# Two score tiles and two maximum pairs between the third and fourth value tile of the unit ahead, denominators behind them

## The chip, the cores and the metric

The kernel runs on one core of a Trainium2 chip. The metric is the device time of one execution in microseconds (us), the median of three runs. Engines are named as in the profile: PE (TensorE matmuls), PEld (its weight loads), DVE (VectorE), ACT (ScalarE), POOL (GpSimd), SP (SyncE, which issues the DMAs).

## The reference

Two batches of 512 tokens with 128 features go through a cross attention with 16 heads of 64 and then through a feed-forward block with 16 gated experts. The latents (queries) are the normalised tokens; keys and values come from 154 context rows and from the 512 latents. What bears on the change is the attention:

```python
q = (lat @ Wq).reshape(b, q_len, HEADS, DIM_HEAD).transpose(0, 2, 1, 3)
kv_input = jnp.concatenate([x, lat], axis=1)
k = (kv_input @ Wk).reshape(b, f + q_len, HEADS, DIM_HEAD).transpose(0, 2, 1, 3)
v = (kv_input @ Wv).reshape(b, f + q_len, HEADS, DIM_HEAD).transpose(0, 2, 1, 3)
sim = jnp.einsum('bhqd,bhfd->bhqf', q * SCALE, k)
sim = sim - jax.lax.stop_gradient(jnp.max(sim, axis=-1, keepdims=True))
alphas = jax.nn.softmax(jnp.where(kv_mask, sim, -jnp.inf), axis=-1)
out = jnp.einsum('bhqf,bhfd->bhqd', alphas, v)
return out.transpose(0, 2, 1, 3).reshape(b, q_len, INNER) @ Wo
```

## The kernel before, in words

The attention is cut into 16 units, one for each pair of heads of each batch (units 0 to 7 are batch 0, 8 to 15 batch 1). A unit has 512 queries and 672 key columns, held as KT = 6 key tiles of 128 (one of them mostly context remainder). For each unit PE makes:

- eight *maximum pairs* (`max_scores`, L949 to L955): rough scores from the high parts alone, for 4 query tiles times 2 halves of the keys, two heads side by side in one psX tensor of two banks. DVE reduces each pair to row maxima (`maxima`, L642 to L650, one TENSOR_REDUCE a pair), joins the halves (`join`, L652, one small TENSOR_TENSOR from SBUF to SBUF), and PE turns them (`max_rows`, L963).
- six *score tiles* (`score_tile`, L970 to L981): 16 matmuls of 64 rows by 128 columns, keys across queries in three split products and the negated maxima, into psS[n % 2]. ACT takes the exponential of each tile (`exp_tile`, L415 to L420). Tile n waits until the exponential of tile n - 2 has left its bank (L972).
- six *value tiles* (`weigh_values`, L983 to L992): V times the exponentials, four matmuls of 128 rows by 64 columns each, summed over the tiles in `value_bank` = left[1], the first bank of psX[1].
- *denominators* (`denominators`, L994 to L1000): ones times the sum over tiles, which POOL makes from the exponentials (`sums`, L342 to L354: one TENSOR_TENSOR for tiles 0 and 1, four more for tiles 2 to 5), into `den_bank` = right[1], the second bank of psX[1]. DVE inverts them (`invert`, L626 to L634: transpose, reciprocal, transpose) and multiplies (`norm_out`, L636 to L640); then PE projects out.

psX has two tensors, psX[0] and psX[1], of two banks each. Maximum pair n of every unit goes to psX[n % 2], so odd pairs share banks with the values and denominators of the unit ahead, and PE waits for `on_done` (norm_out finished) before pair 1.

The work is staggered by hand. While PE is in `unit(u)` (L1022 to L1045) it makes, in this order: keys, values and queries of unit u + 1 or u (`project_k`, `project_v`, `project_q`), the output projection of u - 2, the turned maxima of u, value tiles 0 to 4 of u - 1, the denominators of u - 1, value tile 5 of u - 1, and then, in `score_tiles` (L1047 to L1079): pair 0 of u + 1, score tiles 0 and 1 of u, pair 1, score tile 2, pairs 2 and 3, tile 3, pair 4, tile 4, pair 5, tile 5, pairs 6 and 7. Value tiles are in the text "j0 to j5", score tiles "S0 to S5", pairs "max 0 to max 7", the exponentials "exp 0 to exp 5", the reductions "reduce 0 to reduce 7".

DVE runs for each unit, in order: `k_low`, `q_low`, `add_out`, `invert` and `norm_out` of u - 1, the eight reductions of u + 1, `join` (L665 to L684). In unit 1, in place of `add_out`, it makes batch 1's context with `context_turned` (L575 to L581: a scaling out of PSUM, a scaling, and two TENSOR_TENSORs with both inputs in SBUF, L580 and L581, the second behind a wait for the first). PE in unit 1 waits for its end (`kv_ready` of 4, L1055) just before max 0. POOL runs `sums` of units 0, then `expert_weights_low` (L356 to L361, "w_lo" in the trace), sums of unit 1, and so on.

Unit 0 has no value tiles ahead of its scores; the last unit has value tiles and denominators of unit 14 but no maximum pairs (`last_unit`, L1081). The experts follow behind it.

Of the kernel before, what the change touches and what calls it, by code (L numbers as in the profile page):

```python
# [14 lines left out]
P = 128  # L15
# [25 lines left out]
BIG = 1e30  # L41
STU = KT
LAST_SUMS = 4
COMB_AT = 10
WEIGH_AT = 14


def build(nc, ctx, xt, xT, cx, mask, maskT, lngb, wqkv, wo, gate_w, gate_b, w1, w3, w2, ws2, ident, sel, own, out):
# [144 lines left out]
    def h_tile(g):  # L193

        return h_kept[CHUNKS[g][1]] if kept(g) else hT[g % 3][:, :]

    def den_bank(u):

# [340 lines left out]
    def _(dve):  # L539
# [99 lines left out]
            dve.wait_ge(pv_done, u + 1)  # L639
            nc.vector.tensor_tensor(on[:, :], value_bank(u), rden[:, :], ALU.mult).then_inc(on_done, 1)  # L640

        def maxima(u, ns, joint=True):  # L642
            if joint:

                dve.wait_ge(joined, u)
            for n in ns:

                dve.wait_ge(sm_done, u * 2 * QT + n + 1)
                nc.vector.tensor_reduce(nm2[:, n // 2, n % 2, :], psX[n % 2][:, :].rearrange("p (h n) -> p h n", h=2)[:, :, 0:HALF],  # L649
                                        AX.X, ALU.max, negate=True).then_inc(max_done, 1)  # L650

        def join(u):  # L652
# [12 lines left out]
        def unit(u, par, pb=None, prev=True):  # L665
            other = 1 - par
            k_low(u + 1, other)
            q_low(u + 1, other)
            if pb is not None:
                add_out(u - 2, pb)  # L670
            elif prev:

                dve.wait_ge(pre_pe, 4)
                dve.wait_ge(kv_ready, 3)
                context_turned(1, right[0][:, 0:RW + P])
            if prev:
                invert(u - 1)
                norm_out(u - 1)
            else:

                dve.wait_ge(pre_pe, 3)
                latents_turned(1, left[1])
            maxima(u + 1, range(2 * QT))
            join(u + 1)  # L684

        def token_stats(b):
# [17 lines left out]
        dve.wait_ge(pool_normed, QT)  # L704
        stats_of(1, lat[1]).then_inc(var_ready, 1)
        k_low(0, 0)
        maxima(0, range(2), joint=False)
        deviations_inverted(1, 0, QT, 5).then_inc(rsd_ready, 1)
        maxima(0, range(2, 2 * QT), joint=False)
        dve.wait_ge(pre_pool, POOL_DONE)  # L710
        join(0)

# [144 lines left out]
    def _(pe):  # L857
# [88 lines left out]
                last = nc.tensor.matmul(psS[1][:, P * t:P * t + P], kvT[:, b, at:at + P], wv[:, :], start=True, stop=True)  # L946
            last.then_inc(v_done, 1)

        def max_scores(u, par, n):  # L949
            t, a = divmod(n, 2)  # L950
            for h in range(2):
                r = slice(DH * h, DH * h + DH)
                last = nc.tensor.matmul(psX[n % 2][:, 512 * h:512 * h + HALF], QH[par][r, P * t:P * t + P],  # L953
                                        KH[par][r, HALF * a:HALF * a + HALF], start=True, stop=True)
            last.then_inc(sm_done, 1)  # L955

        def next_max(u, par, ns):
            for n in ns:

                pe.wait_ge(max_done, u * 2 * QT + n - 1)  # L960
                max_scores(u, par, n)

        def max_rows(u):  # L963

# [52 lines left out]
            pe.wait_ge(on_done, u + 1)  # L1017
            nc.tensor.matmul(out_bank(u), wop[:, :], on[:, :], start=True, stop=True).then_inc(wo_done, 1)  # L1018

        FIRST_J, LAST_J = range(KT - 1), range(KT - 1, KT)  # L1020

        def unit(u, par, nb, vb, prev_out=True):  # L1022
            other = 1 - par

            pe.wait_ge(wq_low, u + 1)

            pe.wait_ge(exp_done, u * STU - 1)
            project_k(nb)

            pe.wait_ge(exp_done, u * STU)  # L1030
            project_v(u, vb)

            pe.wait_ge(max_done, u * 2 * QT + 2 * QT - 1)
            project_q(nb)
            if prev_out:
                project_out(u - 2)
            else:

                pe.wait_ge(con_normed, 1)
                turn_context(1, right[0])  # L1040
            max_rows(u)
            weigh_values(u - 1, other, FIRST_J)
            denominators(u - 1, other)
            weigh_values(u - 1, other, LAST_J)
            score_tiles(u, par, prev_out=prev_out)  # L1045

        def score_tiles(u, par, prev=True, prev_out=True):  # L1047
            other = 1 - par

            pe.wait_ge(q_lo, u + 2)  # L1050
            if prev_out:

                pe.wait_ge(acc_done, u - 1)
            elif prev:

                pe.wait_ge(kv_ready, 4)
            max_scores(u + 1, other, 0)

            pe.wait_ge(k_lo, u + 2)
            pe.wait_ge(rows_out, u + 1)  # L1060
            score_tile(u, par, 0)

            pe.wait_ge(v_out, u + 1)
            score_tile(u, par, 1)
            if prev:

                pe.wait_ge(on_done, u)
            else:

                pe.wait_ge(kv_ready, 3)  # L1070
            max_scores(u + 1, other, 1)
            score_tile(u, par, 2)
            next_max(u + 1, other, (2, 3))
            score_tile(u, par, 3)
            next_max(u + 1, other, (4,))
            score_tile(u, par, 4)
            next_max(u + 1, other, (5,))
            score_tile(u, par, 5)
            next_max(u + 1, other, (6, 7))  # L1079

        def last_unit():  # L1081

# [57 lines left out]

        pe.wait_ge(q_lo, 1)
        pe.wait_ge(k_hi, 1)
        max_scores(0, 0, 0)
        max_scores(0, 0, 1)
        project_v(0, 0)
        next_max(0, 0, (2, 3))

        pe.wait_ge(kv_low, 1)
        pe.wait_ge(k_lo, 1)
        pe.wait_ge(wq_low, 1)  # L1150
        project_k(0)
        next_max(0, 0, range(4, 2 * QT))

        pe.wait_ge(max_done, 2 * QT - 1)
        project_q(0)
# [3 lines left out]

        pe.wait_ge(pre_pool, POOL_DONE)  # L1160
        max_rows(0)
        score_tiles(0, 0, prev=False, prev_out=False)
        unit(1, 1, 0, 0, prev_out=False)
        for i in range(1, PAIRS // 2 - 1):
            unit(2 * i, 0, 0, 0)
# [87 lines left out]
```

## Time and profile before

| what | us |
|---|---|
| median of 3 runs | 376.23 (376.23 to 376.58) |
| the profiled execution, its own time | 377.92 |
| its span, first to last instruction | 376.2 |
| PE busy in the span | 351.3 (93%) |
| DVE busy | 257.5 (68%) |
| POOL busy | 214.0 (57%) |
| ACT busy | 177.5 (47%) |

The mean granted TensorE clock of the span is 0.995. The page gives the busy time of each engine. The chain of waits follows the work that ended last back to front; the timeline lists instructions with their start and length, and in brackets the idle time of the engine ahead of them with what ended it. Consecutive matmuls overlap in the timeline (each start is one step behind the last, and an end is modelled), so the pace of PE is read from start to start. The chain's pieces on PE lie some 0.16 us behind the timeline's starts.

### The profile page before, as it was taken

The page shows a single profiled execution, that of the slowest core. Times are in us where ns is not written, and L with a number is a line of the kernel's source. Part 1 is how long each engine was busy: PE and PEld are TensorE (multiplying, and loading weights), DVE is VectorE, ACT ScalarE, POOL GpSimd, SP SyncE. Part 2 cuts the span into 40 slices and gives each one's busy share as a digit, 9 for nine tenths or more (in the row PEclk, how much of TensorE's full clock was granted, in tenths as well). Part 3 has the DMA queues.
Part 4 walks back from the last instruction along what each step waited for, and adds up shares of the span by engine and source line. Part 5 has one row for each costly group of instructions (what it writes and reads, how often), then busy time and mean ns, then how long its engine had stood idle before and what let it go on. Part 6 is the DMA issues. An engine that isn't in the chain of part 4 may idle for free.

```text
span 376.2 us, 5741 instructions
## 1 busy us (share of the span) xinstructions
PE 351.3 (93%) x2105; PEld 212.9 (57%) x2105; DVE 257.5 (68%) x440; ACT 177.5 (47%) x224; POOL 214.0 (57%) x126
## 2 busy tenths in 40 slices
PE   0689999999999999999999999999999999799995
PEld 0367574747474747474747465656565554366551
DVE  5877885848484848484849494857576763578564
ACT  2247573727272727272737273636354654047320
POOL 3355979876676758584949494949493906100000
PEclk9999999999999999999999999999999999899999
DMA  6510000000000000000000000000000001500061
GB/s 174 174 34 16 7 16 14 17 28 2 28 2 28 2 28 5 24 9 21 9 21 12 19 16 14 16 14 14 2 14 2 7 2 50 186 2 0 32 205 49
DMA packets 13696, 12.32 MB, mean 33 GB/s; under 512 B 2260, under 2 KB 10952, under 8 KB 13672
## 3 DMA queue, kind: packets, MB, share of 16 engines
q1 hardware_dynamic: 13384, 11.92, 10.3%
q8 instruction: 17, 0.28, 0.3%
q10 hardware_dynamic: 288, 0.07, 0.1%
q14 instruction: 7, 0.06, 0.0%
HBM read 11.39 MB, written 0.59 MB: 32 GB/s over the span
## 4 chain that ended last, share of the span: by engine, by line
PE 82%; DVE 6%; ACT 5%; SPq 2%; DMA 2%; issue 1%; DVEq 0%
PE psS L979 21%; PE psX L989 21%; PE psX L953 6%; PE psS L946 6%; ACT PR L419 5%; PE psX L999 4%; PE psX L1018 3%; PE psS L923 3%; SPq L282 2%; PE psS L928 2%; PE psX L967 2%; DVE nm L649 2%; PE psX L910 1%; PE psS L989 1%; PE psX L912 1%
## 5 line engine op out<-in xcount | busy, mean ns | idle before, releaser
L353 POOL TENSOR_TENSOR SUM<-SUM,PR 128x1024 f32<-128x1024 f32 x62 | 147.2, 2374 | 5.8
L649 DVE TENSOR_REDUCE nm<-psX 128x2 f32<-128x672 f32 x128 | 104.6, 853 | 17.0 <-PE psX L953 15.8
L348 POOL TENSOR_TENSOR SUM<-PR 128x1024 f32<-128x1024 f32 x16 | 38.4, 2399 | 83.4 <-ACT PR L419 71.2
L989 PE MATMUL psX<-PR,V 128*64 128x512 f32 x360 | 83.2, 596 | 0.0
L419 ACT ACTIVATE PR<-psS,kbias 128x1024 f32<-128x1024 f32 x32 | 33.9, 1113 | 93.0 <-PE psS L979 92.9
L419 ACT ACTIVATE PR<-psS 128x1024 f32<-128x1024 f32 x64 | 65.5, 1027 | 12.5 <-PE psS L979 11.5
L629 DVE STREAM_TRANSPOSE dturn<-psX 128x512 f32<-128x512 f32 x15 | 10.8, 717 | 62.8 <-PE psX L999 62.8
L989 PEld LDWEIGHTS psX<-PR,V 128*64 128x64 f32 x360 | 24.6, 137 | 45.2 <-issue 45.2
L953 PE MATMUL psX<-KH,QH 64*128 64x336 f32 x256 | 41.5, 358 | 2.3 <-ACT KH L408 0.9
L979 PE MATMUL psS<-QH,KH 64*128 64x512 f32 x192 | 40.1, 413 | 2.2 <-ACT PR L419 0.2
L953 PEld LDWEIGHTS psX<-KH,QH 64*128 64x128 f32 x256 | 24.2, 186 | 27.0 <-issue 13.7
L979 PE MATMUL psS<-QR,KR 64*128 64x512 f32 x192 | 38.2, 391 | 0.0
L979 PE MATMUL psS<-QH,KL 64*128 64x512 f32 x192 | 38.1, 390 | 0.0
L979 PE MATMUL psS<-QL,KH 64*128 64x512 f32 x192 | 38.0, 390 | 0.0
L658 DVE TENSOR_TENSOR nmw<-nm 128x8 f32<-128x8 f32 x16 | 27.3, 1707 | 0.6
L522 ACT ACTIVATE sil<-psX 128x512 f32<-128x512 f32 (+1 forms) x18 | 10.7, 597 | 31.7 <-PE psX L912 31.7
L946 PE MATMUL psS<-wv,kvT 128*128 128x128 f32 x192 | 25.4, 285 | 0.0
L946 PEld LDWEIGHTS psS<-wv,kvT 128*128 128x128 f32 x192 | 24.6, 200 | 0.8 <-issue 0.8
L979 PEld LDWEIGHTS psS<-QH,KH 64*128 64x128 f32 x192 | 18.2, 184 | 10.5 <-ACT PR L419 8.1
L910 PE MATMUL psX<-x_hi,w_hi 128*128 128x512 f32 (+1 forms) x36 | 19.0, 527 | 2.8 <-DVE psS L801 2.5
L979 PEld LDWEIGHTS psS<-QR,KR 64*128 64x128 f32 x192 | 18.3, 184 | 4.0
L979 PEld LDWEIGHTS psS<-QH,KL 64*128 64x128 f32 x192 | 18.2, 184 | 4.0
(183 smaller groups left out, 483.5 us busy)
## 6 DMA issues: line engine op xcount, KB each, us to landing
PR<-comb_rows SPq DMA_DIRECT2D x32, 128.0 KB, 2.9
wqk<-in_wqkv SPq DMA_DIRECT2D x16, 128.0 KB, 2.0
wv<-in_wqkv SPq DMA_DIRECT2D x16, 64.0 KB, 1.8
wop<-in_wo SPq DMA_DIRECT2D x16, 64.0 KB, 1.7
w1s<-in_w SPq DMA_DIRECT2D x1, 544.0 KB, 5.1
w3s<-in_w SPq DMA_DIRECT2D x1, 544.0 KB, 7.8
x_tok<-in_xt SPq DMA_DIRECT2D x2, 256.0 KB, 3.5
acc<-in_xT SPq DMA_DIRECT2D x1, 512.0 KB, 8.4
```

What stands on the lines that cost most here:

```text
L348: nc.gpsimd.tensor_tensor(s[:, :, :], pr[:, 0], pr[:, 1], ALU.add).then_inc(sum_step if tiles > 2 else sum_done, 1)
L353: nc.gpsimd.tensor_tensor(s[:, :, :], s[:, :, :], pr[:, t], ALU.add)\
L419: nc.scalar.activation(PR[par][:, n, :, :].rearrange("p h s -> p (h s)"), psS[n % 2][:, :], ACT.Exp, scale=SCALE, **bias)\
L649: nc.vector.tensor_reduce(nm2[:, n // 2, n % 2, :], psX[n % 2][:, :].rearrange("p (h n) -> p h n", h=2)[:, :, 0:HALF], AX.X, ALU.max, nega ...
L658: nc.vector.tensor_tensor(nmw[:, :, :, 0], nm2[:, :, 0, :], nm2[:, :, 1, :], ALU.min).then_inc(joined, 1)
L910: nc.tensor.matmul(dst, w13_hi[:, k, cols], x2_hi[:, b, :], start=True, stop=False)
L923: nc.tensor.matmul(sum_bank(b), w2s[0:rows, c, :], h_tile(g)[0:rows, :], start=first, stop=last)\
L946: last = nc.tensor.matmul(psS[1][:, P * t:P * t + P], kvT[:, b, at:at + P], wv[:, :], start=True, stop=True)
L953: last = nc.tensor.matmul(psX[n % 2][:, 512 * h:512 * h + HALF], QH[par][r, P * t:P * t + P], KH[par][r, HALF * a:HALF * a + HALF], start= ...
L979: last = nc.tensor.matmul(psS[n % 2][:, 512 * h:512 * h + S], k[r, :], q[r, :], start=j == 0, stop=j == len(parts) - 1)
L989: last = nc.tensor.matmul(value_bank(u)[cols, :], V[par][:, j, cols], PR[par][:, j, h, :], start=j == 0, stop=j == KT - 1)
L999: last = nc.tensor.matmul(den_bank(u)[DH * h:DH * h + DH, :], ones[:, :], SUM[par][:, h, :], start=True, stop=True)
```

## The change

Behind value tile 2 of the unit ahead PE now makes max 0, S0, S1 and max 1 (`first_scores`), then the denominators, then value tiles 3 to 5, then max 2, S2, max 3, S3, max 4, S4, max 5, S5, max 6, max 7 (`other_scores`). Since the values occupy psX[1] meanwhile, maximum pairs 0, 1, 2, 4 and 6 go to psX[0] and 3, 5 and 7 to psX[1] (`MAX_HOME`); a pair waits for the reduction of the pair that had its home last. The wait for `on_done` now stands before max 3. On DVE, reduce 0 and reduce 1 stand before `invert` and `norm_out`, reduce 2 to 7 behind. The first unit's own pairs, made in the prologue, keep their homes. The last unit also has the split 3 + 3 of its value tiles around the denominators, without scores between.

```diff
--- before.py
+++ after.py
@@ -41,6 +41,8 @@
 BIG = 1e30
 STU = KT
 LAST_SUMS = 4
+
+MAX_HOME = (0, 0, 0, 1, 0, 1, 0, 1)
 COMB_AT = 10
 WEIGH_AT = 14
 
@@ -194,6 +196,15 @@
 
         return h_kept[CHUNKS[g][1]] if kept(g) else hT[g % 3][:, :]
 
+    def max_home(n, first):
+
+        return psX[n % 2 if first else MAX_HOME[n]]
+
+    def home_free(n, first):
+
+        older = [m for m in range(n) if max_home(m, first) is max_home(n, first)]
+        return older[-1] + 1 if older else 0
+
     def den_bank(u):
 
         return psS[0][:, 0:512] if isinstance(u, int) and u == UNITS - 1 else right[1]
@@ -639,14 +650,14 @@
             dve.wait_ge(pv_done, u + 1)
             nc.vector.tensor_tensor(on[:, :], value_bank(u), rden[:, :], ALU.mult).then_inc(on_done, 1)
 
-        def maxima(u, ns, joint=True):
+        def maxima(u, ns, joint=True, first=False):
             if joint:
 
                 dve.wait_ge(joined, u)
             for n in ns:
 
                 dve.wait_ge(sm_done, u * 2 * QT + n + 1)
-                nc.vector.tensor_reduce(nm2[:, n // 2, n % 2, :], psX[n % 2][:, :].rearrange("p (h n) -> p h n", h=2)[:, :, 0:HALF],
+                nc.vector.tensor_reduce(nm2[:, n // 2, n % 2, :], max_home(n, first)[:, :].rearrange("p (h n) -> p h n", h=2)[:, :, 0:HALF],
                                         AX.X, ALU.max, negate=True).then_inc(max_done, 1)
 
         def join(u):
@@ -674,13 +685,15 @@
                 dve.wait_ge(kv_ready, 3)
                 context_turned(1, right[0][:, 0:RW + P])
             if prev:
+                maxima(u + 1, range(2))
                 invert(u - 1)
                 norm_out(u - 1)
+                maxima(u + 1, range(2, 2 * QT), joint=False)
             else:
 
                 dve.wait_ge(pre_pe, 3)
                 latents_turned(1, left[1])
-            maxima(u + 1, range(2 * QT))
+                maxima(u + 1, range(2 * QT))
             join(u + 1)
 
         def token_stats(b):
...
@@ -946,19 +959,20 @@
                 last = nc.tensor.matmul(psS[1][:, P * t:P * t + P], kvT[:, b, at:at + P], wv[:, :], start=True, stop=True)
             last.then_inc(v_done, 1)
 
-        def max_scores(u, par, n):
+        def max_scores(u, par, n, first=False):
             t, a = divmod(n, 2)
             for h in range(2):
                 r = slice(DH * h, DH * h + DH)
-                last = nc.tensor.matmul(psX[n % 2][:, 512 * h:512 * h + HALF], QH[par][r, P * t:P * t + P],
+                last = nc.tensor.matmul(max_home(n, first)[:, 512 * h:512 * h + HALF], QH[par][r, P * t:P * t + P],
                                         KH[par][r, HALF * a:HALF * a + HALF], start=True, stop=True)
             last.then_inc(sm_done, 1)
 
-        def next_max(u, par, ns):
+        def next_max(u, par, ns, first=False):
             for n in ns:
-
-                pe.wait_ge(max_done, u * 2 * QT + n - 1)
-                max_scores(u, par, n)
+                if home_free(n, first):
+
+                    pe.wait_ge(max_done, u * 2 * QT + home_free(n, first))
+                max_scores(u, par, n, first)
 
         def max_rows(u):
 
@@ -1017,7 +1031,7 @@
             pe.wait_ge(on_done, u + 1)
             nc.tensor.matmul(out_bank(u), wop[:, :], on[:, :], start=True, stop=True).then_inc(wo_done, 1)
 
-        FIRST_J, LAST_J = range(KT - 1), range(KT - 1, KT)
+        FIRST_J, LAST_J = range(KT // 2), range(KT // 2, KT)
 
         def unit(u, par, nb, vb, prev_out=True):
             other = 1 - par
@@ -1040,11 +1054,12 @@
                 turn_context(1, right[0])
             max_rows(u)
             weigh_values(u - 1, other, FIRST_J)
+            first_scores(u, par, prev_out=prev_out)
             denominators(u - 1, other)
             weigh_values(u - 1, other, LAST_J)
-            score_tiles(u, par, prev_out=prev_out)
-
-        def score_tiles(u, par, prev=True, prev_out=True):
+            other_scores(u, par)
+
+        def first_scores(u, par, prev=True, prev_out=True):
             other = 1 - par
 
             pe.wait_ge(q_lo, u + 2)
@@ -1062,21 +1077,23 @@
 
             pe.wait_ge(v_out, u + 1)
             score_tile(u, par, 1)
+            next_max(u + 1, other, (1,))
+
+        def other_scores(u, par, prev=True):
+            other = 1 - par
+            next_max(u + 1, other, (2,))
+            score_tile(u, par, 2)
             if prev:
 
                 pe.wait_ge(on_done, u)
             else:
 
                 pe.wait_ge(kv_ready, 3)
-            max_scores(u + 1, other, 1)
-            score_tile(u, par, 2)
-            next_max(u + 1, other, (2, 3))
-            score_tile(u, par, 3)
-            next_max(u + 1, other, (4,))
-            score_tile(u, par, 4)
-            next_max(u + 1, other, (5,))
-            score_tile(u, par, 5)
-            next_max(u + 1, other, (6, 7))
+            max_scores(u + 1, other, 3)
+            for n in range(3, KT):
+                score_tile(u, par, n)
+                next_max(u + 1, other, (n + 1,))
+            next_max(u + 1, other, (KT + 1,))
 
         def last_unit():
 
...
```

Elsewhere the prologue's calls pass `first=True`, and unit 0 calls `first_scores` and `other_scores` one behind the other.

## Rows read from the trace of the kernel before

**Rows 1.** The page: an engine's busy time, share of the span, instructions.

```profile
PE 351.3 (93%) x2105; PEld 212.9 (57%) x2105; DVE 257.5 (68%) x440; ACT 177.5 (47%) x224; POOL 214.0 (57%) x126
```

**Rows 2.** Chain of waits, 183 to 202 us (start us, us, what).

```profile
193.17 0.86 PE psX L989 x4
194.02 0.35 PE psX L953 x2
...
195.35 1.12 ACT PR L419
...
201.71 0.35 PE psS L928
```

**Rows 3.** Waits, 60 to 290 us (us in total, times, longest).

```profile
PEld psS L979 <- ACT PR L419: 6.3, 13, 0.5
PEld psX L953 <- DVE nm L649: 6.3, 24, 0.3
```

**Rows 4.** Timeline of PE, 191.3 to 202.8 us.

```profile
196.05 0.33 PE L953 MATMUL psX<-KH,QH 64*128 64x336 f32 x2
...
196.85 0.40 PE L979 MATMUL psS<-QL,KH 64*128 64x512 f32 x2
...
197.31 0.41 PE L979 MATMUL psS<-QR,KR 64*128 64x512 f32 x2
...
198.54 0.42 PE L979 MATMUL psS<-QR,KR 64*128 64x512 f32 x2
...
199.31 0.40 PE L979 MATMUL psS<-QL,KH 64*128 64x512 f32 x2
```

**Rows 5.** Timeline of all engines, 180 to 222 us: DVE, ACT, POOL.

```profile
193.21 0.72 DVE L629 STREAM_TRANSPOSE dturn<-psX 128x512 f32<-128x512 f32 x1 [4.67 <-PE psX L999]
...
195.00 0.69 DVE L640 TENSOR_TENSOR on<-psX,rden 128x512 f32<-128x512 f32 x1
...
197.75 1.03 ACT L419 ACTIVATE PR<-psS 128x1024 f32<-128x1024 f32 x1 [0.28 <-PE psS L979]
...
200.03 9.72 POOL L353 TENSOR_TENSOR SUM<-SUM,PR 128x1024 f32<-128x1024 f32 x4
```

**Rows 6.** Timeline of unit 0, 24 to 72 us.

```profile
32.02 0.86 DVE L649 TENSOR_REDUCE nm<-psX 128x2 f32<-128x672 f32 x1 [1.15 <-PE psX L953]
...
32.45 0.39 PE L979 MATMUL psS<-QL,KH 64*128 64x512 f32 x2
```

**Rows 7.** Timeline of unit 1: PE and DVE, 24 to 72 us.

```profile
41.27 4.51 PE L989 MATMUL psX<-PR,V 128*64 128x512 f32 x20
...
43.15 0.31 DVE L580 TENSOR_TENSOR kvT<-kvT,valid 128x160 f32<-128x160 f32 x1
43.49 2.37 DVE L581 TENSOR_TENSOR kvT<-kvT,lat 128x160 f32<-128x160 f32 x1
...
47.68 0.42 PE L953 MATMUL psX<-KH,QH 64*128 64x336 f32 x2
47.69 0.25 DVE L631 RECIPROCAL dinv<-dturn 128x16 f32<-128x16 f32 x1
...
47.97 0.71 DVE L633 STREAM_TRANSPOSE rden<-dinv 128x512 f32<-128x512 f32 x1
```

**Rows 8.** Timeline of POOL, 44 to 80 us.

```profile
43.27 2.41 POOL L353 TENSOR_TENSOR SUM<-SUM,PR 128x1024 f32<-128x1024 f32 x1
45.63 2.57 POOL L359 TENSOR_TENSOR w_lo<-w1s,w_hi 128x1088 fp32r<-128x1088 f32 x1
```

**Rows 9.** Lines L658 and L581: duration ns least/median/most, first and last start us.

```profile
L658 DVE TENSOR_TENSOR nmw<-nm x16: 174/1786/1947, 27.8 to 294.6; 128x8 f32<-128x8 f32 x16
...
L581 DVE TENSOR_TENSOR kvT<-kvT,lat x2: 375/1370/2365, 14.8 to 43.5; 128x160 f32<-128x160 f32 x2
```

**Rows 10.** Timeline of the last unit, 301 to 301.9 us.

```profile
299.07 2.37 POOL L353 TENSOR_TENSOR SUM<-SUM,PR 128x1024 f32<-128x1024 f32 x1
...
301.58 0.65 PE L999 MATMUL psX<-SUM,ones 128*64 128x512 f32 x2
```

More of the change, by code:

```diff
@@ L706, in _ @@
         k_low(0, 0)
-        maxima(0, range(2), joint=False)
+        maxima(0, range(2), joint=False, first=True)
         deviations_inverted(1, 0, QT, 5).then_inc(rsd_ready, 1)
-        maxima(0, range(2, 2 * QT), joint=False)
+        maxima(0, range(2, 2 * QT), joint=False, first=True)
         dve.wait_ge(pre_pool, POOL_DONE)
@@ L1142, in _ @@
         pe.wait_ge(k_hi, 1)
-        max_scores(0, 0, 0)
-        max_scores(0, 0, 1)
+        max_scores(0, 0, 0, first=True)
+        max_scores(0, 0, 1, first=True)
         project_v(0, 0)
-        next_max(0, 0, (2, 3))
+        next_max(0, 0, (2, 3), first=True)
         pe.wait_ge(kv_low, 1)
@@ L1151, in _ @@
         project_k(0)
-        next_max(0, 0, range(4, 2 * QT))
+        next_max(0, 0, range(4, 2 * QT), first=True)
         pe.wait_ge(max_done, 2 * QT - 1)
@@ L1161, in _ @@
         max_rows(0)
-        score_tiles(0, 0, prev=False, prev_out=False)
+        first_scores(0, 0, prev=False, prev_out=False)
+        other_scores(0, 0, prev=False)
         unit(1, 1, 0, 0, prev_out=False)
```

## The prediction, made before the changed kernel was run

> **What bounds the kernel now.** The page first: PE is busy for 93% of the span [rows 1], DVE, ACT and POOL far less, so what is off PE counts only where PE waits for it. The chain of waits comes next: in each unit it stays on PE from the first projection to the last maximum pair. Its pieces give the pace: a value tile costs 0.86 us; the denominators have as many matmuls and cost the same. A maximum pair in a run of scores costs 0.15, but max 0, the first matmuls of 64 rows behind those of 64 columns, takes 0.35, and so does the first matmul of the keys behind max 7, where the next, alike one, takes 0.15 [rows 2]. So a change of matmul shape costs 0.20. The list of waits says what else PE loses: 13 times, once a unit, S2 waits for exp 0, 0.5 us at most, and 24 times a pair waits for a reduction, 0.3 at most [rows 3]. The timeline of one unit gives their price at PE. Matmuls of a score tile go in steps of 0.23. S1 ends at 196.05; with max 1 (0.15) behind it and a step, S2's second step would be at 196.43, and it is at 196.85: 0.42 lost. The last step of S3 is at 198.54, so S4's second would be at 198.54 + 0.23 + 0.15 + 0.23 = 199.15, and it is at 199.31: 0.16 lost to max 4's wait [rows 4]. Max 7 waits too, behind the same reductions after as before.
>
> **The change in a usual unit (2 to 14, thirteen of them).** I walk PE through one unit in the times of rows 4. Values start at 187.84: S0 started 8 steps ahead of 196.05, at 194.21, less 0.35 for max 0 and 7 x 0.86.
> - Three value tiles end at 190.42. Max 0 with its shape change: 190.77. S0 and S1, 8 steps: 192.61. Max 1: 192.76 (reduce 0, 0.86 long [rows 6], is done by 191.9).
> - Denominators with a **new shape change**: 192.76 + 0.20 + 0.86 = 193.82. No row shows this very change (64 rows by 128 columns to 128 by 64); its bounds are 0 and 0.20, and I take 0.20, the price of both neighbours [rows 2].
> - Three value tiles: 196.40. Max 2 with the second **new shape change**, 0.35: S2 starts at 196.75, its second step is at 196.98. Exp 0 and exp 1 are long done: S2's wait of 0.42 is gone.
> - Max 3 needs `on_done`. Invert takes 1.79 from its start to norm_out's [rows 5] and starts at some 194.0, so norm_out waits for the values only: they land at 196.6, norm_out takes 0.69 [rows 5], 197.3. S2 ends at 197.67; max 3 is not late, by about 0.2. Reduce 2 stands behind norm_out on DVE: done at 198.2, needed by max 4 at 198.74. The wait of 0.16 is gone as well.
> - **What is late next** is S4. Exp 2 starts 0.44 behind S2's last step (197.31 to 197.75) and takes 1.03 [rows 4, 5]; S2's last step is now at 197.44, so exp 2 ends at 198.91. From the end of an exponential that PE waits for to the tile's second step it was 0.38 (exp 0 ended at 195.35 + 1.12 = 196.47 [rows 2]): 199.29, where without wait it would be 199.12. New wait 0.17. Behind S4 all is as before, max 7's wait too.
>
> So 0.20 + 0.20 + 0.17 added, 0.42 + 0.16 removed: S4's second step at 199.29 stands against 199.31. **Nothing gained, 0.0 +- 0.1 a unit, +- 1.3 over thirteen.** ACT's and DVE's moved work is covered by PE's; if DVE came 0.2 later, max 3 would wait. POOL's sums start with exp 1, earlier; the second op waits for exp 2 and starts at 199.0 instead of 200.03 [rows 5], so the denominators find them done. No DMA is issued elsewhere; SP waits on projections and POOL's weights, none of which is later in a unit.
>
> **Unit 0** has no values between. Max 1 now shares a home with max 0 and max 2, so max 2 must wait for reduce 1. Max 1 comes when it did, reduce 1 runs from 32.02 to 32.88 [rows 6], max 2 starts at 32.93, S2's second step comes 0.49 later, 33.42, where it was 32.45 [rows 6]: 0.97 late, of which 0.15 is won back to S4 (2.31 us between the second steps of S2 and S4 instead of 2.46, as above). Unit 1 begins 0.82 late.
>
> **Unit 1** holds the large term. `kv_ready` of 4 is waited for before max 0, and max 0 is now ahead of the denominators and three value tiles. Values start at 41.27 [rows 7] + 0.82 = 42.09 and three tiles end at 44.7. The context on DVE: L580 ran at 43.15, between two POOL operations, and L581, issued at 43.49 inside POOL's operation of 43.27 to 45.68, took 2.37 instead of 0.38 and ended 0.18 behind it [rows 7, 8, 9]. The joins say the same in each unit: 0.17 in unit 0, with POOL idle, 1.79 in the middle [rows 9]. 0.82 later, L580 falls at 43.97, inside that POOL operation, and comes out at 45.86; L581, linked behind it, then meets w_lo, which runs from 45.63 to 48.20 [rows 8], and ends at 48.4. Max 0 starts at 48.45 where it started at 47.68 [rows 7]: 0.77 late. Between max 0 and the unit's end there are now also the denominators, three values and two shape changes, 0.86 + 2.58 + 0.40 = 3.84, less the 0.42 - 0.17 + 0.16 that the waits give back: 3.43. Unit 1 ends 4.2 late. The bounds: L581 slips in ahead of w_lo, 46.2, and the sum is 2.0; or one more POOL operation comes between, 0.7 more, 4.9. I take 4.2, as both SBUF-only operations met POOL's in the row nearest to it.
>
> **The last unit.** The denominators of unit 14 come two value tiles earlier, but POOL is not ready: its last sum ended at 299.07 + 2.37 = 301.44 and PE began at 301.58 [rows 10], bound by it. With sums 1.04 earlier (200.03 to 199.0) PE begins at 300.54, values end at 300.54 + 0.88 + 2.58 = 304.0, where it was 301.58 + 0.88 + 0.86 = 303.3: 0.7 late. The chain goes on with PE there.
>
> **Sum:** 4.2 + 0.7 + 0.0 = +4.9. The profiled execution takes 377.92, its span 376.2, so 1.7 lies around it; the median of the runs is 376.23. In the profile I expect a span of 381.1; for the median 376.23 + 4.9 = **381.1 us**. A measurement of this kernel tells 0.2%, 0.75 us, from no change.
>
> **Rivals.**
> - *L581 slips in* (0.13). If L581 gets its operands before w_lo takes hold, max 0 starts at 46.2. For it: L581's first run, at 14.8, took 0.38 [rows 9]. Against it: the joins. 381.1 - 2.2 = 378.9.
> - *Shape changes are free* (0.12). If PE loads the denominators' and max 2's weights under the matmuls ahead, 13 x 0.40 = 5.2 goes: 375.9, no change. It decides when both together cost under 0.4 - (4.9 - 0.75) / 13 = 0.08. For it: the trace has not the first kind. Against it: both kinds that it has cost 0.20 [rows 2]. The Trainium skill, TensorEngine Tiling (Array Packing), Key Properties, says that changing the tiling mode drains TensorE; the trace agrees with 0.20, and by that rule this rival falls.
> - *Invert is locked out by POOL* (0.05). POOL's first sum now runs from 194.2 to 196.6, under invert. If L631 and L633, from SBUF to SBUF, had to wait for its end, norm_out would end at 196.6 + 0.25 + 0.71 + 0.69 = 198.3 and S4's second step, by way of max 3, come 0.62 later, 13 x 0.62 = 8.1: 389.2. Against it: in unit 1 both ran within w_lo at 0.25 and 0.71 [rows 7, 8], the lengths that they have with POOL idle. The Trainium skill, Advanced Engine Details and Errata, 2x-2p Requirements, names source and destination in SBUF as a condition for reading through two ports, and the page says that GpSimd's operations and such ones block each other; if the two run so, this rival holds by that rule and the sum is 389.2; by the row it is 381.1, and I go by the row.
>
> **How the numbers follow.** The forecast has 0.65, 379.8 to 382.4 by the units' +- 1.3; the rivals 0.13, 0.12, 0.05; 0.05 is left for what I don't see. The range takes in the first rival with its spread and the upper bound of unit 1: **377.6 to 383.1**. Faster 0.07 (free changes and L581 slipping in, or a usual unit better than I see), same 0.08, slower 0.85.
>
> **What would show it.** Right: in unit 1 PE stands some 3.7 us before max 0 for DVE L581, with L581 ending some 0.2 behind w_lo; in unit 0 max 2 waits 1.1 for reduce 1; in usual units S2 has no wait, S4 waits for exp 2, the denominators' first steps stand 0.2 further apart than a pair and a step, and the unit is as long as before; in the last unit denominators wait for POOL. Wrong: usual units shorter or longer by over 0.2, or max 0 of unit 1 before 47.

## The result, and the profile after

The changed kernel takes **382.76 us** (median of four runs, 382.46 to 383.83); four runs of the kernel before beside it gave 376.4. The ratio is 1.0168, with a 95% interval of 1.0141 to 1.0196: some 6.4 us slower, where 4.9 were foreseen. PE's busy time is the same as before within 1 us, so what came in is mostly waiting: its share falls from 93% [rows 1] to 92% on the page of the changed kernel.

```profile
PE 350.3 (92%) x2105; PEld 211.5 (56%) x2105; DVE 248.9 (65%) x440; ACT 177.6 (47%) x224; POOL 213.8 (56%) x126
```

The profiled execution of the changed kernel is its 382.46, with a span of 380.7; the span shown of before was 376.2.

The lengths of the units say where the time went. A unit's length is taken from the start of its key projection on PE to the next one's (L928 before, L941 after), from the timelines of the two kernels; unit 14 makes the last key projection, so its length ends, and the last unit's begins, at the first transposes of the last unit (`turn`, L860 before, L873 after). In a kernel that makes the same units sixteen times, this is sharper than the whole time, which scatters by 1 to 2 us with what lies outside the units: the stretch ahead of unit 0 takes 21.1 to 21.8 us in six of the twelve traces of this document and 23.0 to 23.2 in the other six, and at the start of the experts PE's clock falls in most of them and not in all. One execution of all that follow, 384.38 us in the kernel of three edits together, was in a slower state, over 1.5% above the fastest of its kernel, and is left out of that kernel's numbers.

| stretch | before | after | difference | foreseen |
|---|---|---|---|---|
| start of the span to unit 0 | 22.99 | 21.17 | -1.82 | 0 |
| unit 0 | 14.24 | 15.06 | +0.82 | +0.82 |
| unit 1 | 18.12 | 23.67 | **+5.55** | +3.4 |
| units 2 to 13, each | 18.29 | 18.25 | -0.04 (12 times: -0.46) | 0.0 |
| unit 14 (to `turn`) | 19.05 | 18.96 | -0.09 | 0.0 |
| last unit (`turn` to `turn_comb`) | 19.95 | 20.64 | +0.69 | +0.7 |
| what follows | 62.40 | 62.21 | -0.19 | 0 |
| span | 376.2 | 380.7 | +4.5 | +4.9 |

The first row is no part of the change: the work there is the same in both kernels, and a second trace of the changed kernel, the last run below, has 23.14 in this row. What differs is PE's pace: the twelve matmuls of the first V projection take 2.93 us in the trace of before and 1.60 in that of the changed kernel, though the granted clock reads 1.00 in both. Without this row the spans differ by 6.3, as the medians do by 6.4.

**A usual unit.** PE's rows of one unit (timeline of the changed kernel, 213 to 224 us; columns as in [rows 4]: start, us, engine, line, operation):

```profile
213.06 0.42 PE L966 MATMUL psX<-KH,QH 64*128 64x336 f32 x2
...
215.17 0.32 PE L966 MATMUL psX<-KH,QH 64*128 64x336 f32 x2
215.41 1.08 PE L1013 MATMUL psX<-SUM,ones 128*64 128x512 f32 x4
216.32 2.75 PE L1003 MATMUL psX<-PR,V 128*64 128x512 f32 x12
219.00 0.42 PE L966 MATMUL psX<-KH,QH 64*128 64x336 f32 x2
...
219.49 0.39 PE L993 MATMUL psS<-QL,KH 64*128 64x512 f32 x2
...
221.03 0.39 PE L993 MATMUL psS<-QR,KR 64*128 64x512 f32 x2
...
221.80 0.40 PE L993 MATMUL psS<-QL,KH 64*128 64x512 f32 x2
```

From max 1 (215.17) to the values (216.32) it is 1.15; the pair is 0.15 and the denominators 0.86, so the first new shape change costs 0.14. From the values to S2's second step it is 3.17; three value tiles are 2.58, the pair 0.15 and a step 0.23, so the second one costs 0.21. S2 has no wait in front of it any more [rows 4]. S4 has one: from the last step of S3 to its second it is 0.77 where 0.61 would be undelayed, so 0.16. The list of waits of the changed kernel (80 to 290 us; us in total, times, longest) has it eleven times, and has eleven waits for reductions, where the kernel before has 22 in the same stretch:

```profile
PEld psS L993 <- ACT PR L430: 2.7, 11, 0.2
PEld psX L966 <- DVE nm L660: 2.5, 11, 0.2
```

`invert` now runs under POOL's first sum. The timeline of DVE and POOL in the same unit shows that this costs it nothing: the reciprocal and the second transpose have their old lengths [rows 7] inside POOL's operation of 216.64 to 219.00, and norm_out then waits for the values, not for them:

```profile
216.64 2.36 POOL L359 TENSOR_TENSOR SUM<-PR 128x1024 f32<-128x1024 f32 x1 [2.85 <-ACT PR L430]
217.29 0.25 DVE L642 RECIPROCAL dinv<-dturn 128x16 f32<-128x16 f32 x1
217.58 0.71 DVE L644 STREAM_TRANSPOSE rden<-dinv 128x512 f32<-128x512 f32 x1
219.18 0.69 DVE L651 TENSOR_TENSOR on<-psX,rden 128x512 f32<-128x512 f32 x1 [0.90 <-PE psX L1003]
```

**Unit 0.** Max 2 waits for reduce 1, which holds the home that they now share (timeline, 29.5 to 33 us; in brackets PE's idle time and what ended it). S2's second step comes 10.41 behind the start of the unit, where it came 9.46 behind it ([rows 6], unit start 22.99): 0.95 late at this place, 0.82 at the unit's end.

```profile
30.19 0.86 DVE L660 TENSOR_REDUCE nm<-psX 128x2 f32<-128x672 f32 x1 [1.16 <-PE psX L966]
...
31.10 0.42 PE L966 MATMUL psX<-KH,QH 64*128 64x336 f32 x2 [0.95 <-DVE nm L660]
...
31.58 0.40 PE L993 MATMUL psS<-QL,KH 64*128 64x512 f32 x2
```

**Unit 1** (timeline, 40 to 52 us):

```profile
38.93 4.88 POOL L364 TENSOR_TENSOR SUM<-SUM,PR 128x1024 f32<-128x1024 f32 x2
...
41.36 0.43 DVE L589 TENSOR_SCALAR kvT<-psX,gb 128x160 f32<-128x160 f32 x1
...
41.83 2.08 DVE L590 TENSOR_SCALAR lat<-lat,kvT 128x160 f32<-128x160 f32 x1
...
43.77 2.48 POOL L370 TENSOR_TENSOR w_lo<-w1s,w_hi 128x1088 fp32r<-128x1088 f32 x1
43.83 2.59 DVE L591 TENSOR_TENSOR kvT<-kvT,valid 128x160 f32<-128x160 f32 x1
46.20 0.80 POOL L344 TENSOR_TENSOR wq_lo<-wqk,wq_hi 128x256 fp32r<-128x256 f32 x1
46.46 0.73 DVE L592 TENSOR_TENSOR kvT<-kvT,lat 128x160 f32<-128x160 f32 x1
...
47.33 0.65 PE L966 MATMUL psX<-KH,QH 64*128 64x336 f32 x2 [4.27 <-DVE kvT L592]
...
47.75 0.66 PE L993 MATMUL psS<-QH,KH 64*128 64x512 f32 x2
...
48.17 0.66 PE L993 MATMUL psS<-QL,KH 64*128 64x512 f32 x2
```

Three operations of the context in a row end just behind a POOL operation: L590 at 43.91, POOL's sum at 43.81; L591 at 46.42, w_lo at 46.25; L592 at 47.19, wq_lo at 47.00. PE stands 4.27 us before max 0. And then it is slow: the steps of S0 and S1 are 0.42 to 0.43 apart, where they were 0.23 apart in the same tiles elsewhere. The busy times by stretch (columns: stretch, its length, busy us of each engine with instructions, granted clock, DMA share, GB/s) show why:

```profile
40.00:47.00 7.00, 3.06 (x16) 0.87 (x13) 6.60 (x6) 1.51 (x4) 6.86 (x4) 1.00 0.01 4
47.00:50.50 3.50, 3.17 (x16) 2.80 (x18) 1.04 (x2) 0.78 (x1) 0.01 (x1) 0.54 0.13 37
50.50:56.00 5.50, 5.50 (x36) 2.50 (x34) 3.57 (x6) 1.45 (x2) 2.36 (x1) 0.99 0.00 0
```

Behind the wait the granted clock is at its lower level (0.54 over the stretch) and back at 50.5. From 47.75 to 50.71 seven steps take 2.96; at 0.23 they would take 1.61. Max 0 took 0.42 to S0's first step, where a usual unit has 0.25 (the start of S0 there is at 213.31). That is 1.35 + 0.17, some 1.5 us on top of the wait.

**The last unit** (timeline, 294 to 306 us): as foreseen, the denominators wait for POOL's last sum, 0.67 us beyond the end of the third value tile.

```profile
304.54 1.08 PE L1013 MATMUL psX<-SUM,ones 128*64 128x512 f32 x4 [0.67 <-POOL SUM L364]
```

### The profile page after: what moved, and what is told of

Same layout as the page of the kernel before. It is cut to its first block, busy times and chain, and to the rows that moved or that the text cites. A ratio compares the mean times of both kernels' runs of the same rounds, so it can differ in the third digit from the quotient of the medians.

```text
span 380.7 us, 5741 instructions
## 1 busy us (share of the span) xinstructions
PE 350.3 (92%) x2105; PEld 211.5 (56%) x2105; DVE 248.9 (65%) x440; ACT 177.6 (47%) x224; POOL 213.8 (56%) x126
## 4 chain that ended last, share of the span: by engine, by line
PE 83%; DVE 8%; POOL 3%; ACT 3%; issue 2%; DMA 1%; DVEq 0%; POOLq 0%
PE psS L993 24%; PE psX L1003 19%; PE psX L966 7%; PE psS L959 5%; PE psX L1013 4%; PE psS L936 3%; PE psX L1032 3%; POOL SUM L364 2%; PE psX L923 2%; PE psS L941 2%; PE psX L925 2%; PE psX L924 2%; PE psX L981 1%; PE psS L1003 1%; PE psS L943 1%
## 5 line engine op out<-in xcount | busy, mean ns | idle before, releaser
L660 DVE TENSOR_REDUCE nm<-psX 128x2 f32<-128x672 f32 x128 | 106.5, 854 | 64.8 <-PE psX L966 64.8
L966 PE MATMUL psX<-KH,QH 64*128 64x336 f32 x256 | 44.1, 356 | 7.8 <-DVE kvT L592 4.3
L959 PE MATMUL psS<-wv,kvT 128*128 128x128 f32 x192 | 24.1, 275 | 0.0
L959 PEld LDWEIGHTS psS<-wv,kvT 128*128 128x128 f32 x192 | 23.4, 191 | 0.7 <-issue 0.7
L651 DVE TENSOR_TENSOR on<-psX,rden 128x512 f32<-128x512 f32 x15 | 10.4, 692 | 13.4 <-PE psX L1003 13.4
L993 PEld LDWEIGHTS psS<-QL,KH 64*128 64x128 f32 x192 | 18.6, 188 | 0.7
```

The lines of the kernel that those rows point to most:

```text
L660: nc.vector.tensor_reduce(nm2[:, n // 2, n % 2, :], max_home(n, first)[:, :].rearrange("p (h n) -> p h n", h=2)[:, :, 0:HALF], AX.X, ALU.m ...
L966: last = nc.tensor.matmul(max_home(n, first)[:, 512 * h:512 * h + HALF], QH[par][r, P * t:P * t + P], KH[par][r, HALF * a:HALF * a + HALF] ...
L993: last = nc.tensor.matmul(psS[n % 2][:, 512 * h:512 * h + S], k[r, :], q[r, :], start=j == 0, stop=j == len(parts) - 1)
```

## The experiments

The theory after the result: the usual units are worth nothing or a few hundredths, and all that is lost is lost in three places, units 0 and 1 and the last one, of which unit 1's loss is the context held on DVE by one POOL operation after another, plus the clock. Rivals: the usual units carry some of the loss; the wait of unit 1 is not POOL's doing; the context's wait, once taken away, only moves to the next thing that is late. Every kernel below is the changed kernel with one edit, unless it says otherwise, timed beside the kernel before on one chip (376.29 us for the first four, 376.8 for the others).

### Unit 1 alone in the old order

```diff
-            weigh_values(u - 1, other, FIRST_J)
-            first_scores(u, par, prev_out=prev_out)
+            old = u == 1 and not prev_out
+            weigh_values(u - 1, other, range(KT - 1) if old else FIRST_J)
+            if not old:
+                first_scores(u, par, prev_out=prev_out)
             denominators(u - 1, other)
-            weigh_values(u - 1, other, LAST_J)
+            weigh_values(u - 1, other, range(KT - 1, KT) if old else LAST_J)
+            if old:
+                first_scores(u, par, prev_out=prev_out)
             other_scores(u, par)
```

(and on DVE, in unit 1, `invert` and `norm_out` ahead of all reductions; the homes stay new)

> Theory (the loss stands in unit 1, where max 0 now waits for the context): with unit 1 alone back in the old order of value tiles, denominators and scores, PE has 5.5 us less to lose there; unit 0's 0.8, the last unit's 0.5 and half a microsecond of the context's own delay stay: 377.8 us, between 377.2 and 378.5. Rival (the new order costs 0.3 to 0.4 us in each unit, and unit 1 is only where it is seen first): 382.4 or more.

381.25 us (380.07 to 381.56), ratio 1.0115 (1.0079 to 1.0150). A miss: unit 1 falls from 23.67 to 20.70, not to 18.12. Its timeline (40 to 55 us) says why:

```profile
43.76 2.08 DVE L590 TENSOR_SCALAR lat<-lat,kvT 128x160 f32<-128x160 f32 x1
45.69 2.50 POOL L370 TENSOR_TENSOR w_lo<-w1s,w_hi 128x1088 fp32r<-128x1088 f32 x1
45.76 2.62 DVE L591 TENSOR_TENSOR kvT<-kvT,valid 128x160 f32<-128x160 f32 x1
...
48.41 0.73 DVE L592 TENSOR_TENSOR kvT<-kvT,lat 128x160 f32<-128x160 f32 x1
```

The context is held as long as in the changed kernel, though PE's order in the unit is the old one: it is unit 0's 0.82, as the run with unit 0's old homes shows below, that brings it behind the gap in POOL's work through which it had slipped [rows 7, 8]. With the old order PE has three more value tiles and the denominators to do meanwhile, so it waits only 0.87, and its clock stays at 1.00. The rest of the excess is the new homes': max 1 and max 2 wait 0.79 and 0.96 for reductions that stand behind `norm_out` here.

### POOL's w_lo out of the way

```diff
         sums(0, 0)
-        expert_weights_low(0, w1s)
         sums(1, 1)
+        expert_weights_low(0, w1s)
         expert_weights_low(1, w3s)
```

> POOL's first w_lo is moved behind the sums of unit 1, nothing else. Theory (L591 and L592 are held by POOL's operations on SBUF): L591 is no longer held 2.5 us, the context ends near 44.8 instead of 47.2 in the trace, PE's wait falls from 4.3 to about 1.9 us, and if the granted clock stays up behind the shorter wait another 1.4 us goes: 379.0 us, between 378.6 and 380.6. Rival (the context is late because DVE starts it late, whatever POOL does): no change, 382.8.

381.09 us (379.56 to 383.39), ratio 1.0127 (1.0071 to 1.0182); unit 1 takes 19.97, 3.7 less. Timeline, 40 to 50 us:

```profile
43.79 2.05 DVE L590 TENSOR_SCALAR lat<-lat,kvT 128x160 f32<-128x160 f32 x1
45.70 0.73 POOL L344 TENSOR_TENSOR wq_lo<-wqk,wq_hi 128x256 fp32r<-128x256 f32 x1
45.76 0.84 DVE L591 TENSOR_TENSOR kvT<-kvT,valid 128x160 f32<-128x160 f32 x1
46.64 0.32 DVE L592 TENSOR_TENSOR kvT<-kvT,lat 128x160 f32<-128x160 f32 x1
47.11 0.42 PE L966 MATMUL psX<-KH,QH 64*128 64x336 f32 x2 [2.11 <-DVE kvT L592]
```

L590 is held as before by POOL's last sum. But L591 now meets the short wq_lo and takes 0.84 instead of 2.59, and L592 meets nothing: 0.32. That POOL's operations set the end of the context is shown with this. The wait is 2.16 shorter and the clock stayed at 1.00 behind it, which is the other 1.5 of the 3.7. The median misses what was expected all the same, by 0.5 above the interval; the trace has 23.10 us ahead of unit 0, 1.9 more than the changed kernel's, so the unit's length decides here and not the time.

### PE kept busy through the wait

While PE waits for the context in unit 1 it makes 17 pairs of matmuls of KH by QH into psS[0], which S0 then overwrites; they are work added, whose results nobody reads.

```diff
+                pe.wait_ge(k_lo, u + 2)
+                for _ in range(17):
+                    for h in range(2):
+                        r = slice(DH * h, DH * h + DH)
+                        nc.tensor.matmul(psS[0][:, 512 * h:512 * h + S], KH[par][r, 0:P], QH[par][r, :], start=True, stop=True)
                 pe.wait_ge(kv_ready, 4)
```

> While PE waits for the context in unit 1 it makes 17 pairs of score matmuls (3.9 us) whose result is overwritten; the wait itself stays. Theory (S0 and S1 of unit 1 ran at steps of 0.43 us because the clock fell to its lower level behind 4.3 us without work): the granted clock stays at 1.0, S0 and S1 go in steps of 0.23, 1.4 us less: 381.4 us. Rival (the slow steps come from the transfers or from DVE's work at the same time): steps stay at 0.43, 382.8 us or a little more.

In the trace the clock stays at 1.00 from 47 to 50.5, S0's steps are 0.23 apart, and unit 1 takes 22.17: 1.50 less with the same wait for the context, which is the price of the clock. The time does not show it: 385.09 us (383.76 to 385.4), ratio 1.0215 (1.0179 to 1.0252), the contrary of what was expected. In the profiled execution the part ahead of unit 0 was 1.8 longer than the changed kernel's, and from 330 to 340 us, at the start of the experts, the granted clock was 0.66 where the changed kernel's was 1.00; what follows `turn_comb` was 2.6 longer. Both happen without the filling too: the kernel before has 22.99 ahead of unit 0 and a granted clock of 0.66 from 325 to 330 us, but there the stretch behind `turn_comb` is only 0.2 longer than the changed kernel's. Why the fall costs more here was not tried. The changed kernel itself took 384.63 when it was run again (below), so the medians don't tell the filled kernel from it.

### Two more shape changes a unit

Max 1 moves from ahead of the denominators to behind them, between 128-row matmuls on both sides:

```diff
             score_tile(u, par, 1)
-            next_max(u + 1, other, (1,))
+            if not prev:
+                next_max(u + 1, other, (1,))
...
             denominators(u - 1, other)
+            next_max(u + 1, other, (1,))
             weigh_values(u - 1, other, LAST_J)
```

> Max 1 is moved between the denominators and value tile 3, which doubles the added changes of matmul shape from two to four a unit and moves no other wait. Theory (each change costs 0.14 to 0.20 us on PE): 14 units times two times 0.14 to 0.20, 3.9 to 5.6 us more: 387.5 us. Rival (PE hides the change of shape under the matmuls ahead): 382.8 us.

389.48 us (388.3 to 389.91), ratio 1.0347 (1.0314 to 1.0380), above the 387.5 expected. The usual unit takes 18.60, 0.35 more than the changed kernel's; unit 1 takes 24.58, 0.91 more. Two shape changes cost 0.35, 0.17 each, at a place where nothing else is late: the rival by which they are free falls on the chip and not only by neighbouring rows.

### PE waits only for the read of its bank

Max 0 needs its banks, not the finished context. Here PE waits for L589 alone, and DVE makes the rest of the context between reduce 1 and `invert`:

```diff
-                pe.wait_ge(kv_ready, 4)
+                pe.wait_ge(*ctx_read)
...
                 maxima(u + 1, range(2))
+                if pb is None:
+                    context_masked(1)
                 invert(u - 1)
```

> In unit 1 PE waits only for the operation that reads the context out of the bank that max 0 writes (L589 in the changed kernel), and the three operations behind it stand on DVE between reduce 1 and invert. Theory (PE's wait is for the operations that POOL holds): the wait of 4.3 us and the fall of the clock go, 5 us less: 377.6 us, between 377.0 and 378.3. Rival (the held operations then stop invert and norm_out, and max 3 waits for on_done in their place): 379 to 381 us.

380.03 us (378.88 to 381.31), ratio 1.0099 (1.0065 to 1.0132); unit 1 takes 19.99. The wait before max 0 is gone, and in part it has moved, as the rival had it: the context is held by POOL's next sum, `invert` and `norm_out` stand behind it on DVE, and max 3 waits 2.04 for `on_done`. Timeline, 40 to 54 us (L602 is the masking, L662 norm_out, L979 a maximum pair here):

```profile
46.96 2.36 POOL L360 TENSOR_TENSOR SUM<-PR 128x1024 f32<-128x1024 f32 x1
47.03 2.48 DVE L602 TENSOR_TENSOR kvT<-kvT,valid 128x160 f32<-128x160 f32 x1
...
52.31 0.42 PE L979 MATMUL psX<-KH,QH 64*128 64x336 f32 x2 [2.04 <-DVE on L662]
```

### Unit 0 with the old homes

Unit 0's pairs go to psX[n % 2] again, with the waits of before:

```diff
-                maxima(u + 1, range(2 * QT))
+                maxima(u + 1, range(2 * QT), first=True)
...
-            next_max(u + 1, other, (1,))
+            next_max(u + 1, other, (1,), first=not prev)
```

(and the same for pairs 2 to 7 of unit 0)

> Unit 0 alone makes its maximum pairs in the old order and the old homes. Theory (the 0.8 us that unit 0 loses is what lets the context miss the gap between two of POOL's sums): the context is back in that gap, PE's wait in unit 1 falls from 4.3 to about 2 us, the clock stays up: 0.8 + 2.5 + 1.4, some 4.5 us less, 378.2 us, between 377.6 and 379.5. Rival (unit 0 and unit 1 are separate losses): 0.8 less or nothing, 382.0 to 382.8 us.

Unit 0 takes 14.22, all of its 0.82 back, and unit 1, which is not touched, 19.81 instead of 23.67. Timeline, 38 to 48 us:

```profile
40.94 0.37 DVE L590 TENSOR_SCALAR lat<-lat,kvT 128x160 f32<-128x160 f32 x1
41.23 0.31 DVE L591 TENSOR_TENSOR kvT<-kvT,valid 128x160 f32<-128x160 f32 x1
41.58 2.35 DVE L592 TENSOR_TENSOR kvT<-kvT,lat 128x160 f32<-128x160 f32 x1
...
44.08 0.42 PE L966 MATMUL psX<-KH,QH 64*128 64x336 f32 x2 [1.91 <-DVE kvT L592]
```

L590 and L591 are through before POOL's last sum takes hold, as before [rows 7], and only one operation is held, not three. So 0.82 us in unit 0 cost 3.86 more in unit 1. POOL is not moved by them: w_lo starts 22.6 us behind the start of unit 0 in the kernel before, in the changed one and here, so a delay of unit 0 makes only the context late against it. The profiled execution took 378.26; the median of four is 380.28 (378.26 to 381.23), ratio 1.0102 (1.0073 to 1.0132), 0.8 above the interval expected: the other three, of which there is no trace, had a mean clock of 0.991 instead of 0.995.

### The last unit with its old split, and the three together

```diff
-            weigh_values(u - 1, 0, FIRST_J)
+            weigh_values(u - 1, 0, range(KT - 1))
             denominators(u - 1, 0)
-            weigh_values(u - 1, 0, LAST_J)
+            weigh_values(u - 1, 0, range(KT - 1, KT))
```

> The last unit alone has its value tiles split 5 + 1 around the denominators again. Theory: PE no longer waits for POOL's last sum, 0.5 us less, 382.3 us; in the trace the first denominators follow the fifth value tile at once. Rival (the wait only moves): no change, 382.8 us.

> The three together: unit 0's old homes, PE waiting for the one reading operation in unit 1, the last unit's old split. Theory (all that the change loses stands in these three places, and a usual unit gains 0.04 us): 376.4 - 0.5, 375.9 us, between 375.5 and 376.6. Rival (usual units lose): 378 us or more.

The first: 383.43 us (382.25 to 385.87), ratio 1.0198 (1.0156 to 1.0239), which settles nothing; in the trace the last unit goes from 20.64 to 19.73, and the denominators no longer wait.

The second, with this split, unit 0's old homes and PE's short wait, missed by nearly 5 us: 380.64 (378.25 to 381.87, eight runs), ratio 1.0089 (1.0060 to 1.0117). Unit 0 takes 14.24, but unit 1 takes 21.93. Timeline, 45 to 57 us:

```profile
49.02 2.46 POOL L360 TENSOR_TENSOR SUM<-PR 128x1024 f32<-128x1024 f32 x1
49.27 2.39 DVE L603 TENSOR_TENSOR kvT<-kvT,lat 128x160 f32<-128x160 f32 x1
...
54.09 0.65 PE L979 MATMUL psX<-KH,QH 64*128 64x336 f32 x2 [2.58 <-DVE on L662]
54.54 0.62 PE L1006 MATMUL psS<-QH,KH 64*128 64x512 f32 x2
...
54.97 0.63 PE L1006 MATMUL psS<-QL,KH 64*128 64x512 f32 x2
```

The context, moved down DVE's queue, runs into POOL's next sum; max 3 waits 2.58 and the steps behind it are 0.43 apart, the lower clock again. Two cures that each gave unit 1 3.7 to 3.9 us gave it 1.7 together.

### The new order from unit 2 on

Here units 0 and 1 and the last one are as before, in order and homes, and units 2 to 14 as changed:

```diff
+            if not prev_out:
+                weigh_values(u - 1, other, range(KT - 1))
+                denominators(u - 1, other)
+                weigh_values(u - 1, other, range(KT - 1, KT))
+                score_tiles(u, par, prev_out=prev_out)
+                return
             weigh_values(u - 1, other, FIRST_J)
             first_scores(u, par, prev_out=prev_out)
```

(with `score_tiles` of before, called with `first=True` for the homes, and DVE's order to match)

> Units 0 and 1 and the last unit's value tiles are as in the kernel before; the new order and the new homes stand only in the usual units 2 to 14. Theory (all that the change loses stands in the three places, and a usual unit is 0.04 us shorter): unit 1 takes 18.1 us again, each later unit 18.25 instead of 18.29, the last unit no longer waits for POOL; 376.4 - 0.5 - 0.3, 375.6 us, between 375.0 and 376.8. Rival (usual units lose something that the traces of one execution don't show): 378 us or more.

> The changed kernel itself once more, beside the run above. Both theories: 382.8 us, between 382.2 and 384. If executions differ by where the granted clock falls, its trace has the same lengths of unit as the first one from unit 2 on, 18.25 us.

376.09 us (375.22 to 377.62, twelve runs) against 376.82: ratio 0.9973 (0.9947 to 0.9998). Unit 1 takes 18.13, later units 18.25. Unit 0, built as before, takes 15.32 in this trace instead of 14.24: the granted clock is 0.50 there from 25 to 28 us, and the stretch ahead of it is 1.22 shorter than in the trace of before. The change again, beside it: 384.63 (382.7 to 384.86, six runs), ratio 1.0171 (1.0127 to 1.0215), above the 382.2 to 384 expected, with units of 15.06, 23.70 and 18.25 us. All of the loss is in the three places, then. Units 2 to 13 gain 0.47 by their lengths and unit 14 gains 0.09; the last unit gains 0.22, of which 0.15 is the denominators' step: in the kernel before they waited for POOL's last sum [rows 10], which is now done in time. That is 0.8 together, 0.7 by the medians, just beyond what the measurement tells from nothing.

## Why the prediction came out as it did

- **Usual units: 0.0 foreseen, -0.04 measured.** Every step is there: the waits of S2 and max 4 gone, S4's new wait 0.16 (0.17 foreseen), max 3 not late. The one term that was off is the new kind of shape change, 0.14 instead of 0.20; max 2's is 0.21. That has the sign of the 0.55 gained over units 2 to 14.
- **Unit 0: +0.82 foreseen and measured**, by the wait that was named. At S2's second step it was 0.95 instead of 0.97.
- **Unit 1: +3.4 foreseen, +5.55 measured.** The mechanism is the one foreseen, the context between POOL's operations and PE standing before max 0. The size failed, at the step "0.82 later, L580 falls at 43.97": it lets the scaling ahead of L580, which is L590 in the changed kernel, run at its short length. In the traces that one was held too, 2.08 instead of 0.37, so L580's counterpart met w_lo and L581's met wq_lo. That is the upper bound given, "one more POOL operation comes between": max 0 starts 11.10 behind its unit's start, where 48.45 in a unit that starts at 38.05 was 10.40, so 0.70. The other 1.5 are the clock behind PE's idle time, which no step of the prediction had, though it named a wait of 3.7 as a sign of being right. 3.4 + 0.7 + 1.5 = 5.6. The trace of before has a place that could have warned of it: ahead of the experts PE stands 2.54 us, and the steps behind are 0.43 (timeline, 325 to 330 us; granted clock 0.66 over it).

```profile
326.55 0.76 PE L910 MATMUL psX<-x_hi,w_hi 128*128 128x512 f32 x1 [2.54 <-DVE psS L801]
327.11 0.63 PE L911 MATMUL psX<-x_lo,w_hi 128*128 128x512 f32 x1
327.54 0.63 PE L912 MATMUL psX<-x_hi,w_lo 128*128 128x512 f32 x1
```

- **The last unit: +0.7 foreseen, +0.69 measured**, by the wait that was named; the unit in its old split gives 0.91 back, more than it lost, as in the kernel before the denominators waited for POOL too, by 0.15.
- **The median came out 1.7 above the forecast**: outside 379.8 to 382.4, which carried the 0.65, and within the whole range, whose top is unit 1's upper bound with the usual units' spread. The two terms of unit 1 add 2.2, units 2 to 14 take 0.55 back and what follows 0.19, and the kernel before was itself 0.2 above the 376.23 that the forecast started from. That the clock's 1.5, for which the range has no term, still fitted under its top is luck; the later six executions, with their median of 384.63, lie mostly above it.
- **The rivals.** "L581 slips in" has nothing for it in any trace with unit 0's delay and w_lo in its old place. "Shape changes are free" falls by 0.17 each. "Invert is locked out" falls by the reciprocal's 0.25 and the transpose's 0.71 under POOL's sum, while the scaling L590, which also has one input, was held for 2.08. The Trainium skill, SBUF — State Buffer, Who interferes with whom, draws this line: an operation of DVE with one SBUF input contends with GpSimd only in a two-port mode, which scalings can enter, and one with two SBUF inputs contends where GpSimd reads SBUF. The traces agree with it beside POOL's operations of two inputs (sums, w_lo, wq_lo); held to the context, the rule would have spoken for the upper bound of unit 1. Beside POOL's scalings, SBUF to SBUF too, they do not, as far as POOL's spans can be read: in the kernel before, batch 0's context ran its scaling and its two TENSOR_TENSORs at 14.10 to 15.14 us in 0.38, 0.33 and 0.38, while POOL ran four TENSOR_SCALARs from 13.59 to 16.93. The measurement decides: what is shown to hold DVE here is POOL's operations of two inputs.

## What to carry to other kernels

Price a change of order in the odd units (the first, the one with extra work, the last) as carefully as in the usual one: here thirteen usual units gain half a microsecond and three odd ones lose seven. Where a short DVE operation runs through a gap in POOL's work, ask of every operation of that chain, the single-input ones too, what becomes of it if the gap is missed by 0.8 us; and where PE will stand still for microseconds, look in the trace for what the clock did behind its other waits, and price the lower level as a bound. An order that helps only in the usual unit can be given to the usual units alone.

## What was unexpected of the hardware

- A TENSOR_SCALAR from SBUF to SBUF (L590) is held by POOL's two-input operations as much as a TENSOR_TENSOR with two SBUF inputs is: 2.05 to 2.08 us instead of 0.37, ending 0.1 behind POOL's operation.
- PE's clock fell to the lower of its levels behind idle times of 4.27 and 2.58 us (steps of 0.43 instead of 0.23 us), and stayed at the higher behind 0.87, 1.91, 2.04 and 2.11 us. The length of the wait alone does not decide it. Ahead of the experts PE stands 2.54 us in each of the twelve traces; behind that the steps grew to 0.43 within 1 us in nine, the kernel before among them, and stayed at 0.23 up to PE's next wait in three, the changed kernel among them. In the changed kernel's second trace the first four steps behind 4.28 us were still 0.23, and in the trace of the new order from unit 2 on the clock fell at 25 us behind waits of 0.80 and 0.34. What else decides it was not tried.
- The joins, off the path, became shorter: 0.87 us in the median instead of 1.79 [rows 9], without an edit of theirs, since POOL's sums start earlier and the join meets the end of one. In sum they fall from 27.3 to 13.5 us, more than DVE's busy time as a whole (257.5 to 248.9), and PE's step into the turned maxima is 0.86 us in both kernels, so it is worth nothing in the time. The line's durations (ns, least, median, most):

```profile
L669 DVE TENSOR_TENSOR nmw<-nm x16: 175/872/1119, 26.0 to 298.6; 128x8 f32<-128x8 f32 x16
```
